# Thirteen small embedding tables looked up by products with 0/1 matrices instead of by gathers

### What does this kernel compute?

```python
e = jnp.stack([tbl_0[ids[:, 0]], ..., tbl_23[ids[:, 23]]], axis=1)   # (1024, 24, 16), float32
# table rows by feature: 125000, 1000, 1000, 1000, 1250, 12500, 1250, 12500, 125000, 1250, 1000, 12500,
#   12500, 1000, 12500, 1250, 1000, 1250, 125000, 12500, 125000, 1250, 12500, 1000
Xk = X0 = e
for W in (W0, W1, W2):                                               # the compressed interaction network
    Wr = W.reshape(24, Xk.shape[1], 64)
    Xk = jnp.einsum('bfd,bhd,fho->bod', X0, Xk, Wr)
    outs.append(Xk.sum(axis=2))
h = jnp.concatenate([jnp.concatenate(outs, axis=1), dense_ctx], axis=1)
h = jnp.maximum(h @ W_top1 + b_top1, 0.0)
h = jnp.maximum(h @ W_top2 + b_top2, 0.0)
y = h @ W_top3
```

### Which lines change?

Eleven features keep their indirect DMA. For the other thirteen, the whole table is loaded, eight or ten rows to each of 125 partitions, seven tables by the sync queue ahead of all its other loads but the ids, and six by the ScalarE queue. VectorE works out from each id the number of the piece (four or five rows) that holds it; a product with ones spreads these numbers to 125 partitions; comparing them with the partition's own numbers gives the 0/1 matrices, two for each table; TensorE multiplies them with the table, and VectorE masks the right row of the piece and sums. The making of the selection matrices moves from VectorE to ScalarE, and the identity is made from an iota. The splits of quads are joined for the first four. The useless products are now 6 early ones and 20 once quad 4 has landed, on a tile of ones. Declarations of tiles and semaphores are left out.

```diff
+SPLITS = ((0, 1), (2, 3), (4,), (5,))
...
-WARM_UP = 28
+SMALL_ROWS = P - 3
+SMALL_OF = ((4, (1, 2, 3, 10, 13, 16, 23)), (5, (4, 6, 9, 15, 21, 17)))
+SMALL_RUNS = (((1, 3, 1), (10, 3, 3), (23, 1, 1)), ((4, 2, 2), (9, 3, 6), (17, 1, 1)))
+SMALL = tuple(f for _, features in SMALL_OF for f in features)
+SMALL_AT = (0, len(SMALL_OF[0][1]), len(SMALL))
+IDS_BANKS = tuple(range(k, min(k + BANK // P, len(SMALL))) for k in range(0, len(SMALL), BANK // P))
+HALVES = 2
+LARGE = tuple(f for f in range(FEATURES) if f not in SMALL)
+LARGE_OF = tuple(tuple(f for f in LARGE if f // QUAD == i) for i in range(QUADS))
+SMALL_MAX = 5
+TO_INTEGER = 1.5 * 2 ** 23
+EARLY_WARM_UP, WARM_UP = 6, 20
...
-        embedded_rest = sb("embedded_rest", [P, 2, QUAD * DIM])
+        embedded_rest = sb("embedded_rest", [P, QUAD_PAIRS, 2 * QUAD * DIM])
...
+        early, early_masked = products[:].rearrange("p n a m -> p (n a m)"), pool_products[:].rearrange("p n a m -> p (n a m)")
+        small_tables, masked = [], []
+        tables_at = masked_at = 0
+        for rows, features in SMALL_OF:
+            size = len(features) * rows * DIM
+            small_tables.append(early[0:SMALL_ROWS, tables_at:tables_at + HALVES * size].rearrange(
+                "p (k h n) -> p k h n", k=len(features), h=HALVES))
+            masked.append(early_masked[:, masked_at:masked_at + size].rearrange(
+                "p (k t d) -> p k t d", k=len(features), t=rows))
+            tables_at, masked_at = tables_at + HALVES * size, masked_at + size
+        one_hot = early[0:SMALL_ROWS, tables_at:tables_at + HALVES * len(SMALL) * P].rearrange(
+            "p (h k b) -> p h k b", h=HALVES, k=len(SMALL))
+        ids_spread = early_masked[:, masked_at:masked_at + len(SMALL) * P // 2].bitcast(BF16).rearrange(
+            "p (k b) -> p k b", k=len(SMALL))
+
+        ids_banks = [spread_ps[0:SMALL_ROWS, n // 2, n % 2, 0:len(k) * P].rearrange("p (k b) -> p k b", b=P)
+                     for n, k in enumerate(IDS_BANKS)]
+        small_banks = [x2_ps[:, 0], x2_ps[:, 1]]
...
-        gathered = [sem(f"gathered_{i}") for i in range(FEATURES // 2)]
+        gathered = [sem(f"gathered_{i}") for i in range(QUADS)]
...
+        def wait_embedded(engine, i):
+
+            engine.wait_ge(gathered[i], 16 * len(LARGE_OF[i]))
+            engine.wait_ge(small_selected, sum(len(runs) for runs in SMALL_RUNS))
+
+        def split_places(quads):
+
+            of = slice(QUAD * quads[0], QUAD * (quads[-1] + 1))
+            j, h = quads[0] // 2, quads[0] % 2
+            whole = embedded[:, of, :].rearrange("p (h f) d -> p h f d", f=QUAD)
+            rest = embedded_rest[:, j, h * QUAD * DIM:(h + len(quads)) * QUAD * DIM].rearrange(
+                "p (h f d) -> p h f d", f=QUAD, d=DIM)
+            rows = embedded_parts[:, :, j, h * PART_ROWS:(h + len(quads)) * PART_ROWS].rearrange(
+                "p d (h t f) -> p h t f d", t=PARTS, f=QUAD)
+            return whole, rest, [rows[:, :, t] for t in range(PARTS)]
+
...
+        def small_load(engine, k):
+
+            n = 0 if k < SMALL_AT[1] else 1
+            rows, features = SMALL_OF[n]
+            engine.dma_start(small_tables[n][:, k - SMALL_AT[n]].rearrange("p h n -> p (h n)"),
+                             tables[SMALL[k]].rearrange("(p t) d -> p (t d)", t=HALVES * rows)
+                             ).then_inc(small_loaded, 16)
+
         block = ctx.enter_context(nc.Block())
 
         @block.sync
         def _(sp):
             sp.dma_start(ids_sb[:], ids).then_inc(ids_loaded, 16)
+            for k in range(0, len(SMALL), 2):
+                small_load(sp, k)
             sp.dma_start(ident[:], identity).then_inc(select_loaded, 16)
             sp.dma_start(select_f_sb[:], select_f).then_inc(select_loaded, 16)
             sp.dma_start(select_g_sb[:], select_g).then_inc(select_loaded, 16)
...
         def _(pool):
+            nc.gpsimd.iota(column_less_row[:], [[1, P]], base=0, channel_multiplier=-1,
+                           allow_small_or_imprecise_dtypes=True).then_inc(ramps_made, 1)
+            nc.gpsimd.iota(half_parts[:], [[1, HALVES]], base=0, channel_multiplier=HALVES,
+                           allow_small_or_imprecise_dtypes=True).then_inc(ramps_made, 1)
+            nc.gpsimd.iota(row_in_part[:], [[1, SMALL_MAX]], base=0, channel_multiplier=0,
+                           allow_small_or_imprecise_dtypes=True).then_inc(ramps_made, 1)
             pool.wait_ge(ids_loaded, 16)
-            for f in range(FEATURES):
+            for f in LARGE:
                 nc.gpsimd.indirect_dma_start(
                     out=embedded[:, f, :], out_offset=None, in_=tables[f],
                     in_offset=bass.IndirectOffsetOnAxis(ap=ids_sb[:, f:f + 1], axis=0),
-                ).then_inc(gathered[f // 2], 16)
+                ).then_inc(gathered[f // QUAD], 16)
...
-            def keep_warm(n):
+            def keep_warm(n, bank):
 
                 for _ in range(n):
-                    nc.tensor.matmul(x1_ps[:, 0], ident_bf16[:, 0], select_tile[:].rearrange("p f h -> p (f h)")[:, 0:BANK],
-                                     start=True, stop=True)
+                    nc.tensor.matmul(bank, warm[:, 0:P], warm[:], start=True, stop=True)
+
+            def spread_ids(n):
+
+                pe.wait_ge(ids_diagonal, n + 1)
+                k = IDS_BANKS[n]
+                nc.tensor.matmul(ids_banks[n].rearrange("p k b -> p (k b)"), warm[:, 0:SMALL_ROWS],
+                                 ids_spread[:, k.start:k.stop].rearrange("p k b -> p (k b)"), start=True, stop=True
+                                 ).then_inc(ids_spread_made, 1)
+
+            def look_up(n):
+
+                pe.wait_ge(one_hot_made, HALVES * (n + 1))
+                for k in IDS_BANKS[n]:
+                    of = 0 if k < SMALL_AT[1] else 1
+                    size, at = SMALL_OF[of][0] * DIM, k - SMALL_AT[of]
+                    for h in range(HALVES):
+                        mm = nc.tensor.matmul(small_banks[of][:, at * size:(at + 1) * size], one_hot[:, h, k, :],
+                                              small_tables[of][:, at, h], start=(h == 0), stop=(h == HALVES - 1))
+                    if k + 1 in SMALL_AT:
+                        mm.then_inc(small_made, 1)
 
             def transpose_parts():
 
-                pe.wait_ge(pads_cleared, 1)
-                pe.wait_ge(parts_made, QUADS)
+                pe.wait_ge(pads_cleared, 2)
+                pe.wait_ge(parts_made, len(SPLITS))
...
+            pe.wait_ge(warm_ready, 1)
+            keep_warm(EARLY_WARM_UP, x1_ps[:, 0])
+            for n in range(len(IDS_BANKS)):
+                spread_ids(n)
+            pe.wait_ge(small_loaded, 16 * len(SMALL))
+            for n in range(len(IDS_BANKS)):
+                look_up(n)
+            pe.wait_ge(gathered[QUADS - 2], 16 * len(LARGE_OF[QUADS - 2]))
+            keep_warm(WARM_UP, x1_ps[:, 0])
             pe.wait_ge(select_ready, 1)
-            pe.wait_ge(gathered[2 * QUADS - 4], 32)
-            keep_warm(WARM_UP)
             transpose_parts()
-            keep_warm(3)
+            keep_warm(3, x1_ps[:, 0])
...
-            def split(i):
-
-                whole = embedded[:, QUAD * i:QUAD * (i + 1), :]
-                rest = embedded_rest[:, i % 2].rearrange("p (f d) -> p f d", d=DIM)
-                first = PART_ROWS * (i % 2)
-                parts = [embedded_parts[:, :, i // 2, first + QUAD * t:first + QUAD * (t + 1)].rearrange("p d f -> p f d")
-                         for t in range(PARTS)]
-                done = 3 * i
-                dve.wait_ge(gathered[2 * i], 32)
-                dve.wait_ge(gathered[2 * i + 1], 32)
+            def number_parts():
+
+                dve.wait_ge(ids_loaded, 16)
+                for runs, at in zip(SMALL_RUNS, SMALL_AT):
+                    for first, count, stride in runs:
+                        nc.vector.tensor_copy(small_ids[:, at:at + count],
+                                              ids_sb[:, first:first + (count - 1) * stride + 1:stride]
+                                              ).then_inc(small_step, 1)
+                        at += count
+                packed = sum(len(runs) for runs in SMALL_RUNS)
+                dve.wait_ge(small_step, packed)
+                for n, (rows, _) in enumerate(SMALL_OF):
+                    k = slice(SMALL_AT[n], SMALL_AT[n + 1])
+                    nc.vector.tensor_scalar(small_parts[:, k], small_ids[:, k], 1.0 / rows, (1.0 - rows) / (2.0 * rows),
+                                            ALU.mult, ALU.add).then_inc(small_step, 1)
+                dve.wait_ge(small_step, packed + 2)
+                nc.vector.tensor_scalar(small_parts[:], small_parts[:], TO_INTEGER, None, ALU.add).then_inc(small_step, 1)
+                dve.wait_ge(small_step, packed + 3)
+                nc.vector.tensor_scalar(small_parts[:], small_parts[:], TO_INTEGER, None, ALU.subtract
```

(120 more changed lines are left out.)

### What does the profiler show before the change?

One profiled execution on the slowest core, in us unless ns is written; L12 is line 12 of the kernel. 1 busy time (PEld: TensorE's weight loads), 2 busy tenths in 40 slices (PEclk: granted clock), 3 DMA queues, 4 the chain that ended last, 5 costly groups with the idle time before them and its releaser, 6 DMA issues.

```text
span 97.3 us, 1102 instructions; the slowest of 8 cores (96.4 to 97.3 us)
## 1 busy us (share of the span) xinstructions
PE 65.5 (67%) x407; PEld 26.4 (27%) x407; DVE 46.6 (48%) x76; ACT 27.0 (28%) x54; POOL 44.6 (46%) x43
## 2 busy tenths in 40 slices
PE   0000000000099988899998899999999999969992
PEld 0000000000033444322211221222235243448980
DVE  0005541370505053475669886639878188151030
ACT  5000010200001003674595748400420202053231
POOL 0877777777777400460000029999999100000000
DMA  0989999000001026000000000000000000000000
GB/s 20 76 239 213 244 189 210 8 7 7 7 7 7 7 81 79 2 0 0 10 0 0 0 0 0 0 0 0 0 0 7 0 0 0 3 0 7 0 0 0
DMA packets 5799, 3.47 MB, mean 36 GB/s; under 512 B 3457, under 2 KB 5266, under 8 KB 5794
## 3 DMA queue, kind: packets, MB, share of 16 engines
q1 hardware_dynamic: 5024, 3.21, 16.7%
q0 software_dynamic: 768, 0.20, 2.0%
q10 hardware_dynamic: 2, 0.00, 0.0%
HBM read 3.21 MB, written 0.20 MB: 35 GB/s over the span
## 4 chain that ended last, share of the span: by engine, by line
PE 52%; issue 21%; DVE 15%; DMA 6%; ACT 3%; SPq 1%; DVEq 0%
PE x_ps L422 20%; DMA select_g_sb<-in_select_g 6%; PE x_ps L377 5%; PE spread_ps L387 5%; PE spread_ps L368 3%; DVE products L635 3%; PE x_ps L358 3%; DVE embedded_parts L612 3%; PE spread_ps L346 2%; DVE embedded_parts L606 2%; DVE embedded_parts L610 2%; PE spread_ps L584 2%; DVE embedded_rest L608 2%; PE x_ps L462 2%; PE x_ps L387 1%
## 5 line engine op out<-in xcount | busy, mean ns | idle before, releaser
L336 PE MATMUL x_ps<-select_tile,ident_bf 128*128 128x512 bf16 x35 | 10.5, 457 | 26.7 <-issue 26.7
L279 POOL DMA_INDIRECT embedded<-in_tbl,ids_sb x24 | 23.7, 987 | 8.4 <-issue 6.2
L635 DVE TENSOR_TENSOR products<-spread_ps,x_twice 128x1024 f32<-128x1024 f32 x20 | 23.6, 1220 | 8.1 <-PE spread_ps L387 8.0
L422 PE MATMUL x_ps<-products,w_sb 128*64 128x512 f32 x80 | 20.0, 607 | 0.7 <-DVE products L635 0.7
L302 POOL TENSOR_TENSOR pool_products<-pool_spread,x_twice 128x1024 f32<-128x1024 f32 x4 | 9.4, 2361 | 14.7 <-ACT pool_spread L693 14.7
L336 PEld LDWEIGHTS x_ps<-select_tile,ident_bf 128*128 128x128 bf16 x35 | 3.8, 113 | 32.5 <-issue 30.1
L626 DVE TENSOR_TENSOR squares<-squares,spread_ps 112x1024 f32<-112x1024 f32 (+2 forms) x6 | 7.3, 1220 | 4.5 <-PE spread_ps L368 3.1
L606 DVE CAST embedded_parts<-embedded 128x64 bf16<-128x64 f32 x6 | 2.1, 348 | 15.2 <-DMA embedded<-in_tbl,ids_sb 8.2
L292 POOL TENSOR_TENSOR block_x<-grouped_x,mask 128x1536 f32<-128x1536 f32 x2 | 5.7, 2838 | 7.3 <-DMA grouped_x<-x_groups 7.3
L693 ACT ACTIVATE embedded_df<-embedded 128x64 f32<-128x64 f32 x6 | 2.2, 360 | 21.8 <-DMA embedded<-in_tbl,ids_sb 12.4
L693 ACT ACTIVATE squares<-x_ps 112x512 f32<-112x512 f32 (+2 forms) x12 | 6.5, 593 | 3.7 <-PE x_ps L358 3.7
(11 more groups left out here) (77 smaller groups left out, 68.6 us busy)
## 6 DMA issues: line engine op xcount, KB each, us to landing
top_sb<-in_top SPq DMA_DIRECT2D x1, 512.0 KB
w_sb<-in_w SPq DMA_DIRECT2D x5, 96.0 KB
select_f_sb<-in_select_f SPq DMA_DIRECT2D x1, 448.0 KB
embedded<-in_tbl,ids_sb POOLq DMA_INDIRECT x24
w_sb<-in_w SPq DMA_DIRECT2D x1, 384.0 KB
top_z<-in_top SPq DMA_DIRECT2D x3, 128.0 KB
select_g_sb<-in_select_g SPq DMA_DIRECT2D x1, 192.0 KB
x_groups<-embedded_df SPq DMA_DIRECT2D x1, 192.0 KB
```

What stands on the lines that cost most here:

```text
L279: nc.gpsimd.indirect_dma_start(out=embedded[:, f, :], out_offset=None, in_=tables[f], in_offset=bass.IndirectOffsetOnAxis(ap=ids_sb[:, f:f ...
L336: nc.tensor.matmul(x1_ps[:, 0], ident_bf16[:, 0], select_tile[:].rearrange("p f h -> p (f h)")[:, 0:BANK], start=True, stop=True)
L422: mm = nc.tensor.matmul(x2_ps[u * HIDDEN:(u + 1) * HIDDEN, c, :], w1_sb[:, t % 2, t // 2, :], of_q[:, a, :], start=(q == order[0] and a == ...
L635: nc.vector.tensor_tensor(products[:, n % RING], slot_of(c, q, u), x1_twice[:, c, u].unsqueeze(1).broadcast_to([P, 2, BANK]), ALU.mult).th ...
```

### How long did it take before?

| what | value |
|---|---|
| median of 3 runs | 99.31 us (99.3 to 100.17) |
| the profiled execution, its own time | 99.1 us |
| its span, slowest core (all cores: 96.4 to 97.3) | 97.3 us |
| busy in the span: TensorE, VectorE, ScalarE, GpSimd | 65.5, 46.6, 27.0, 44.6 us |
| moved by the DMA queues | 3.47 MB |
| granted TensorE clock, all cores | 1.000 |

### What happened to the run time?

Change in run time: +3.4%.

The changed kernel takes 103.09 us (median of 4 runs, 102.22 to 103.89), the kernel before 99.38 us: a ratio of 1.0345, 95% interval 1.0283 to 1.0408. By the medians it is slower by 3.7 us. The profiled execution took 103.89 us.

A forecast was written before the change was run, and what follows sets the result against it. GpSimd's row of gathers was taken to set the time. Backlog cleared at 21 us plus 6.8 us of useless products puts the transposes near 28 us instead of 35.4, winning 7.5 us: 91.5 us, range 87.5 to 94.5.

The forecast's parts named there:

- The gathers: GpSimd's row ahead of the transposes: the last of 11 starts at 15.2 us instead of 31.57, landing delayed by bulk loads.
- the 6.8 us of the sum: TensorE ahead of the transposes: 20 useless products take about 5.1 + 8 x 0.21 = 6.8 us.
- the backlog: Bulk loads on full DMA engines, plus 4.5 us for the small tables, clear at 21 us likely, 23 us at worst.
- The lookup chain: VectorE's new chain of some 30 operations ends near 17 to 20 us, off the path.
- Work behind the transposes: Everything that follows the transposes keeps its durations.
- The rival: Late tables, lookups on slow TensorE and VectorE's selection in sequence end at 34 us, warm-up behind: about 101 us; chance 0.02.

### Why was the prediction wrong?

The forecast was 91.5 us: eleven gathers instead of 24 end earlier, so the transposes start at 28 us instead of 35.4 us, 7.5 us are won, and nothing of the new work is on the path. Measured were 103.09 us.

The main cause of the outcome is the lookups on TensorE, with what had to wait for them. They start when the tables have landed, at 14.2 to 15.7 us, take 11.4 us, and hold back the selection and all four splits. So the transposes start at 34.7 to 35.9 us on seven cores of the profiled execution (38.7 us on the eighth), where they started at 35.5 to 36.5 us before. Two side effects on top turn a draw into a loss: a product on GpSimd that stretches the last split operation, 2.4 us, and TensorE's idle time ahead of the transposes, 1.2 us. With the GpSimd product made to wait for the splits the kernel took 100.71 us, and with TensorE also kept busy up to the transposes 99.54 us, as long as the kernel before. With 26 of the 52 passes then taken out as well, and all work on VectorE left in, it took 93.65 us. With the tables still loaded, but nothing spread, compared, multiplied or selected, it took 90.93 us. From there to 103.09 us the parts are 8.6 us for the lookups and what hangs on them, 1.2 us and 2.4 us.

- The gathers. The forecast was that the last of 11 starts at 15.2 us, that bulk loads delay its landing to 21 us as the likely case and 23 us at worst, and that the transposes could start near 28 us. That was close to right. The last one started at 16.0 us. In the kernel without lookups quad 4 had landed by 20.5 to 21.3 us and the last rows by 22.9 to 23.6 us, and on its slowest core the transposes started at 28.56 us; its 90.93 us stand beside the forecast 91.5 us. Part of this closeness is luck: 20 useless products took 7.4 us there, not the 6.8 us of the sum, and 99.3 less 7.5 is 91.8 and not 91.5. The split at 18.56 us from which the backlog was read is that of the fifth to eighth feature, not of the fourth to eighth.
- The lookup chain. This is the step that failed: the chain was said to end near 17 to 20 us, beside the backlog and off the path. It was priced by VectorE's operations alone. Those were about right: ids, identity, spreading and comparisons were done at 11.7 us on core 7. TensorE's 52 float32 weight loads of 128 columns, with a pass each, had no term in the sum, nor had the wait for all 13 tables ahead of them. The selection ended at 28.9 us on core 7.
- The pace of the lookups. They came after 6.9 to 8.7 us in which TensorE was idle, and stood 0.219 us apart. In a kernel with 26 useless products put in between, 52 took 6.03 us on the four cores where they ran without a pause, 0.116 us each. So about half of their 11.4 us was the lower level of the clock. The granted clock reads 1.00 for the quick ones, and for the slow ones too on six of eight cores (0.50 on the other two); it is the pace of the 512-column products around them, 0.43 us or 0.21 us, that shows the level. That kernel took 98.7 us, only 0.8 us less than without these 26 products (99.54 us), and why is open: in its traced execution four cores paused within the lookups for 0.5 to 1.8 us, with no wait that the profile names. The Trainium skill, page "TensorE: Matmul & The Clock Gate", section "LDWEIGHTS (loading the stationary operand)", puts a weight load at its columns divided by 1.2, in ns, which would be an estimate of 107 ns for 128 columns and 5.5 us for 52. The distance from one to the next comes near it on the busy TensorE with 0.116 us (a single record reads 0.19 us, as the records overlap); on the one that had been idle it is twice that, and there the measurement decides.
- The splits. Nothing was said of where the first five would go. Before, five of six quads were split between gathers and only 1.5 us of the last stood on the path. Now each split waits for all small rows, and the four take 7.0 us in a row (29.11 to 36.1 us on core 7, if its last operation is counted at 0.48 us).
- Work behind the transposes was said to keep its durations and was given no effect on what is ahead of them. But GpSimd's product of 1,536 columns, which came at 40.1 us, behind the transposes, is now ready at 35.3 us, and met VectorE's last split operation on one core of the profiled execution and stretched it from 0.48 to 2.90 us. Holding it back until the splits are done gave 100.71 us; with it held back and another GpSimd product put in at that moment on all cores, the time was 103.84 us. The Trainium skill, page "SBUF — State Buffer", section "SBUF: two separate sides", says that a VectorE operation with two SBUF inputs and a GpSimd operation that reads SBUF share a port pair under an exclusive lock, and whichever starts first keeps it to its end. The traces agree: the split operation ended 0.34 us after the product in the changed kernel and 0.33 us after it where it was forced, and was never slowed where it started first. The transposes did not keep their 2.1 us either: they took 3.0 to 4.05 us on seven cores, behind an idle TensorE.
- The rival. The way to the other side was late tables, lookups on a slow TensorE and the selection one after another, with 101 us; it was given a chance of 0.02. Its mechanism is the main one that happened. It put the end at 34 us with the warm-up behind; in fact the selection ended at 29 us and the splits, not the warm-up, followed.

### What carries over to other kernels?

When work moves to an engine that was idle, price it on that engine, at the clock that it will have after its idle time, and from the moment at which its last input lands. Ask of each stage that used to overlap with the slow one whether it still has something to overlap with: here five hidden splits and one open one became a row of 7.0 us once all of them waited for the same late rows. And with eight cores the slowest one sets the time, so a collision that one core in eight meets costs in full (2.4 us here); look at the trace of every core, not only at the mean.

### What did the runs show of the hardware?

- A VectorE operation of 64 columns with two SBUF inputs that came 0.3 us behind the start of a GpSimd product of 2.8 to 2.9 us ended only 0.3 us after it (2.81 and 2.90 us instead of 0.48). VectorE's products of one SBUF and one PSUM input were not slowed: in the kernel before, the two that ran beside the same GpSimd product (40.13 to 42.97 us) took 1.22 us each, like the four behind them.
- In the changed kernel the lookups took 11.38 us on cores 0 and 4, whose granted clock read 0.50 during them, and 11.38 us on the other six, where it read 1.00. After an idle stretch the reading alone does not tell the pace.
- TensorE's idle time ahead of the transposes, 2.8 to 5.4 us by core in the profiled execution, cost the clock on seven cores (3.0 to 4.05 us for the 16 transposes) and not on the one with the shortest wait, 2.81 us (2.13 us).
